# Output stored in two parts: an early plain store and adding transfers from GpSimd in the last stage

**Trace summary.** How to read it: one execution, slowest core, us unless ns; L and a number is a source line. 1 busy time by engine, 2 the same in 40 slices (tenths; PEclk the granted TensorE clock), 3 DMA queues, 4 the chain that set the end, 5 groups by cost and what they waited for, 6 DMA issues and landing times. The chain is left out here.

```text
span 831.6 us, 9656 instructions
## 1 busy us (share of the span) xinstructions
PE 604.0 (73%) x2406; PEld 373.9 (45%) x2406; DVE 605.0 (73%) x1167; ACT 322.8 (39%) x662; POOL 288.0 (35%) x257
## 2 busy tenths in 40 slices
PE   3377758998974356666657489998577994999960
PEld 3122224554531234343433234443276463999960
DVE  7499949999970487778786489999488753455535
ACT  2254541444433133322332255554255221455530
POOL 4143345899973000000000011010032574466650
PEclk9999978999995578887887789999855897899995
DMA  5292043433420522243000000000010012233216
GB/s 151 73 174 59 0 151 102 122 119 114 127 76 0 177 89 89 89 140 100 0 0 0 26 13 26 13 0 0 26 52 0 20 51 62 77 97 98 73 40 202
DMA packets 70798, 58.82 MB, mean 71 GB/s; under 512 B 7425, under 2 KB 59105, under 8 KB 70753
## 3 DMA queue, kind: packets, MB, share of 16 engines
q1 hardware_dynamic: 51344, 44.59, 18.2%
q10 hardware_dynamic: 16336, 7.39, 4.9%
q0 software_dynamic: 3072, 6.31, 2.3%
HBM read 38.83 MB, written 14.73 MB: 64 GB/s over the span
## 5 line engine op out<-in xcount | busy, mean ns | idle before, releaser
L169 POOL TENSOR_TENSOR s_n_rstd<-s_n_ve,s_n_half 128x4 f32<-128x4 f32 x32 | 34.0, 1061 | 253.4 <-DVE s_n_ve L165 253.4
L1917 POOL DMA_INDIRECT routed_rows_dram<-s_o,s_token x64 | 61.2, 957 | 47.0 <-issue 30.0
L846 DVE TENSOR_TENSOR_SCAN s_state<-arena,psum 128x1024 f32<-128x1024 f32 x32 | 73.1, 2283 | 0.8
L1830 PE MATMUL psum<-s_xT,s_w 128*128 128x128 f32 x512 | 69.5, 280 | 0.1
L790 PE MATMUL psum<-s_prod,centre 128*128 128x512 f32 x128 | 63.9, 623 | 3.7 <-POOL s_prod L719 3.6
L1830 PEld LDWEIGHTS psum<-s_xT,s_w 128*128 128x128 f32 x512 | 63.9, 196 | 0.5 <-DVE s_w L1892 0.5
L1077 PE MATMUL psum<-gu,s_hqT 128*128 128x352 f32 x64 | 36.8, 668 | 36.5 <-DVE s_hid L1142 30.2
L719 POOL TENSOR_TENSOR s_prod<-s_rs,s_state 128x1024 f32<-128x1024 f32 x24 | 56.9, 2372 | 16.2 <-DVE s_state L846 14.0
L1306 PE MATMUL psum<-s_us,w_bc 128*128 128x512 f32 x128 | 60.0, 616 | 2.4 <-ACT s_th L1426 2.4
L623 PE MATMUL psum<-s_mixed,w 128*128 128x512 f32 x80 | 44.7, 693 | 16.1 <-DVE s_mixed L539 16.1
L768 PE MATMUL psum<-s_upper,pick 128*128 128x512 f32 x80 | 40.4, 506 | 15.5 <-DVE s_state L846 9.0
(11 more groups left out here) (234 smaller groups left out, 1445.4 us busy)
## 6 DMA issues: line engine op xcount, KB each, us to landing
s_rs<-r_rows_dram SPq DMA_DIRECT2D x48, 256.0 KB, 3.5
s_xs<-X SPq DMA_DIRECT2D x18, 256.0 KB, 2.3
s_xt<-sorted_rows_dram SPq DMA_DIRECT2D x8, 516.0 KB, 4.1
arena<-L_ffn_routed_gate_w_dram SPq DMA_DIRECT2D x8, 512.0 KB, 3.9
arena<-n_L_ffn_routed_up_w_dram SPq DMA_DIRECT2D x8, 512.0 KB, 4.8
arena<-L_ffn_routed_down_w_dram SPq DMA_DIRECT2D x16, 256.0 KB, 5.3
sorted_rows_dram<-empty ACTq DMA_DIRECT2D x1, 2128.5 KB, 28.6
s_x<-in_L_attn_x_dram SPq DMA_DIRECT2D x8, 256.0 KB, 3.0
```

Source lines behind the costliest of these rows:

```text
L846: dve.tensor_tensor_scan(flat(st[:, g % 3]), flat(decay[:, g // NQ % 2]), flat(V[g % 2]), 0.0, ALU.mult, ALU.add).then_inc(s_st, 1)
L1830: mm = pe.matmul(GU[n % 4][:, c * P:(c + 1) * P], w[:, n % 2, c * P:(c + 1) * P], xT[:, n % 2, :], start=True, stop=True)
L1917: pool.indirect_dma_start(routed_rows, bass.IndirectOffsetOnAxis(ap=token[:, g % 2, n % GROUP:n % GROUP + 1], axis=0), o[:, n % RING, :], ...
```

**Old kernel.**

| what | before |
|---|---|
| time, median of 3 runs | 831.77 us |
| time of the profiled execution | 833.36 us |
| its span | 831.6 us |
| last scatter issue begins | 805.42 us |
| first load of the last stage is issued | 814.28 us |
| first multiply of the last stage | 816.95 us |
| last add ends | 828.37 us |
| VectorE busy over the span | 605.0 us (73%) |
| GpSimd busy over the span | 288.0 us (35%) |
| software-made DMA queue (GpSimd) | 3072 packets, 6.31 MB |

**Task.**

```python
# second feed-forward part, x is (4096, 128) after reshape
shared_out = swiglu(h, shared_gate_w, shared_up_w, shared_down_w)
topk_ids   = argmax(h @ gate_w)               # one of 32 experts for each token
hs         = h * sigmoid(max(h @ gate_w))[:, None]
routed_out = swiglu(hs sorted by expert, that expert's weights), put back in token order
out        = x + gb * (shared_out + routed_out)
```

**Change tried.**

`xtok`, with x and the gated shared part, is stored to the output once, by one transfer from SyncE's queue behind the first two loads of `experts_run`; SyncE waits for it at that stage's end. In `finish` VectorE only multiplies each block by the gate, in place. GpSimd then sends each block to the output with an adding transfer (`accum_op=ALU.add`), eight of 256 KB, and waits for all eight. The adds on VectorE and the stores on ScalarE's queue are gone.

```diff
@@ experts_run
+        s_base = sem("shared_part_stored")
...
                 load(0)
                 load(1)
+                sp.dma_start(out.rearrange("b (h p) d -> p (b h) d", p=P), xtok[:].rearrange("p (t d) -> p t d", d=D)).then_inc(s_base, 16)
                 for g in range(NGROUP - 2):
                     sp.wait_ge(s_xt, g * GROUP + GROUP)
                     sp.sem_inc(s_turned, 1)
                     sp.wait_ge(s_tok, g + 1)
                     load(g + 2)
+                sp.wait_ge(s_base, 16)
@@ finish
                     dve.wait_ge(s_y[j], 16)
                     dve.tensor_tensor(four(y[:, blk(j)]), four(y[:, blk(j)]), g, ALU.mult).then_inc(s_scaled, 1)
-                    dve.wait_ge(s_scaled, j + 1)
-                    dve.tensor_tensor(xtok[:, blk(j)], y[:, blk(j)], xtok[:, blk(j)], ALU.add).then_inc(s_o, 1)
-
-            @block.scalar
-            def _(act):
+
+            @block.gpsimd
+            def _(pool):
                 for j in range(NB):
-                    act.wait_ge(s_o, j + 1)
-                    act.dma_start(ov[:, j * TILES:(j + 1) * TILES, :], tiles(xtok[:, blk(j)])).then_inc(s_stored, 16)
-                act.wait_ge(s_stored, NB * 16)
+                    pool.wait_ge(s_scaled, j + 1)
+                    pool.dma_start(ov[:, j * TILES:(j + 1) * TILES, :], tiles(y[:, blk(j)]), accum_op=ALU.add).then_inc(s_added, 16)
+                pool.wait_ge(s_added, NB * 16)
```

More of the change, by code:

```diff
@@ L1777, in _, with experts_run @@
                 pool.wait_ge(s_sc, NTILE * 16)
-def experts_run(nc, k, bank, experts, tile_expert, sorted_rows, routed_rows):
+def experts_run(nc, k, bank, experts, tile_expert, sorted_rows, routed_rows, xtok, out):
     ew = 2 * FI + 2 * D
@@ L1920, in _, with finish @@
                     pool.wait_ge(s_sc[r], NSLOT // RING * 16)
-def finish(nc, y, xtok, gate, routed_rows, out):
+def finish(nc, y, gate, routed_rows, out):
     with ExitStack() as ctx:
@@ L1928, in finish @@
         s_y = [sem(f"y_loaded{j}") for j in range(NB)]
-        s_scaled, s_o, s_stored = sem("scaled"), sem("out_ready"), sem("stored")
+        s_scaled, s_added = sem("scaled"), sem("added")
         ov = out.rearrange("b (h p) d -> p (b h) d", p=P)
@@ L1998, in program @@
         route(nc, k, bank, X, xtok, gate, hot, rows, slot, tile_expert, sorted_rows)
-        experts_run(nc, k, bank, arena, tile_expert, sorted_rows, routed_rows)
-        finish(nc, X, xtok, gate, routed_rows, out)
+        experts_run(nc, k, bank, arena, tile_expert, sorted_rows, routed_rows, xtok, out)
+        finish(nc, X, gate, routed_rows, out)
 _INS = ["L0_attn_x", "L0_attn_ddlerp_w", "L0_attn_mix_r", "L0_attn_mix_k", "L0_attn_mix_v", "L0_attn_mix_g",
```

**Forecast.** The prediction took DMA traffic to bound the last stage: 6.3 MB at about 340 GB/s, 18.5 us from 815 to 833.5, plus about 1 us of latency, gives 834.5 us, range 829 to 841.

**After the run.** The kernel now needs 0.94% more time.

The kernel takes 839.79 us (median of four, 838.37 to 840.89) against 831.77 us before (median of four): the ratio is 1.0094, with a 95% interval of 1.0077 to 1.0112, so 6.4 to 9.3 us more. The profiled execution took 838.37 us, the shortest of its four, with a span of 836.6 us.

The account below looks back on a forecast made before the run.

Parts of the forecast that it names:

- the last stage is bound by the DMA engines and VectorE's saving is worth little: Last stage: DMA engines are full from 820 to 826 us, so removing eight adds, 5.5 us of VectorE, gains little.
- an adding transfer costs about twice its bytes: Last stage: an adding transfer must also read the output it adds to, 2.1 MB more, making 6.3 MB in all.
- The other side that the prediction named: Last stage: adds at plain-store pace, issue near 1 us, end at 829.3 us; chance of faster by over 0.2%: 0.21.
- the transfers end 19 us after the first load, and the kernel 1 us later: Last stage: 6.3 MB at about 340 GB/s from 815 ends at 833.5, with about 1 us of latency at 834.5.
- the sum: Last stage: loads, stores and the add's reads, 6.3 MB at about 340 GB/s, 18.5 us, plus about 1 us latency.
- the early store hides with under 0.5 us of harm: Expert stage: a 2.1 MB store, about 7 us of DMA, hides at low engine share; under 0.5 us harm to scatters.
- GpSimd as the issuer sets a floor of 8 to 10 us that gains almost nothing: Last stage: eight GpSimd issues take 8 to 10 us or more from 817.6; last transfer landed at 829 to 831.
- both low terms: Last stage's 18.5 us of transfers plus about 1 us latency, and the expert stage's early store, under 0.5 us harm.

**Why the prediction was right in its direction and too small in its size.**

The main cause: adding transfers moved 182 GB/s, where plain stores to the same places moved 345 from ScalarE's queue and 279 to 295 from GpSimd's, in a stage whose limit is the DMA engines. With everything else kept and only the add taken out of GpSimd's transfers (the output then lacks x and the shared part), the kernel took 833.06 us (1.0017 of the kernel before), against 839.79 us (1.0094) with it; the last stage fell from 23.3 to 16.95 us.

- **That the last stage is bound by the DMA engines and VectorE's saving is worth little: right.** Eight adds of 0.69 us went away, 5.5 us of busy time on the chain that ended last. With plain stores from ScalarE's queue in the adding transfers' place the stage took 16.67 us where it had taken 17.32, so they were worth about 0.65 us. Before the change the engines were already full between 820 and 826 us, at 306 to 345 GB/s, and the same 4.2 MB still had to be loaded and stored.
- **That an adding transfer costs about twice its bytes: right in size, the reason only argued.** The prediction charged 2.1 MB more for the output that is read to be added to, so 4.2 MB at 340 GB/s, 12.4 us for the adding transfers, 6.2 us of it for the read. Taking the add out gave 6.3 us of the stage back. The adding transfers' own pace was 182 GB/s: 2.1 / 0.182 = 11.5 us, against 6.1 us at the 345 GB/s of plain stores alone. With the add in runs of 2 KB it was 206 GB/s, the stage took 21.9 us and the kernel 836.55, so by the traces the price hangs mostly on the bytes (4.9 of 6.3 us); by the times, whose intervals are wide, it is about half. The other side that the prediction named, adding at the pace of a plain store with an end at 829.3 us, didn't come; plain stores themselves took 833.06. The Trainium skill, "DMA: Bandwidth & Descriptors", section "Rules for kernel authors", says that the accumulate reads its destination and writes it later. The lower pace agrees with such a read, but the profile's HBM count doesn't show it: 38.83 MB read with and without the add. That the add itself is slow isn't ruled out.
- **That the transfers end 19 us after the first load, and the kernel 1 us later: here the sum was too small, by 3 us.** The prediction took the full 340 GB/s from 815 us on, so 18.5 us, and an end 20.2 us after the first load at 814.28. The stage took 23.3 us. Two sizes were wrong. The stage starts slowly (193 GB/s from 814 to 816 us, 287 and 282 in the next two stretches of 2 us), as nothing goes out before the first load has landed and been multiplied, and GpSimd's first issue is at 817.02; why loads and the first adds together move no more up to 820 isn't shown. The data ended at about 834.0, 20.7 us after the first load. And the end is later: from the last half microsecond with more than 60 GB/s to the end of the span it is 2.6 us, where 1 us had been put. Two stretches of the kernel after show it (us, busy times, TensorE clock, DMA share, GB/s):

```profile
833.50:834.00 0.50, 0.00 (x0) 0.00 (x0) 0.00 (x0) 0.00 (x0) 0.00 (x0) 0.50 0.56 69
834.00:834.50 0.50, 0.00 (x0) 0.00 (x0) 0.00 (x0) 0.00 (x0) 0.00 (x0) 0.50 0.11 13
```

Neither size is the add's. The same sum without the add's 6.2 us gives 14.0 us from the first load to the end, but that stage took 17.3 us before and 16.7 to 17.0 us with plain stores in the adds' place. So the sum, built from bytes at the full pace, credited the removed adds of VectorE with 3.3 us, though the prediction itself said that they are worth little; put beside the kernel before, it would have been seen to be 3 us short.

- **That the early store hides with under 0.5 us of harm: wrong.** The expert stage took 99.28 us from its first cast to its last scatter issue, against 98.22, and 1.0 to 1.9 us more than before in all five kernels that have the early store (one trace of each). With the early store alone the kernel took 1.0015 (1.0001 to 1.0029) of the time before, about 1.2 us. The prediction read the room for the store from the stretch from 712 to 720 us, where the DMA engines' share was 0.05 to 0.27; but the store moves between 703 and 712 us, right behind the stage's first two loads, which in the kernel before already held the engines at 0.97 from 704 to 708. The harm isn't at the scatters, where it was looked for, but at the start of the stage: there TensorE turns x for the second time 1.5 to 1.6 us after the first and not 0.86, while the DMA engines move up to 348 GB/s. What in that step the store delays wasn't tried.
- **That GpSimd as the issuer sets a floor of 8 to 10 us that gains almost nothing: right as a floor, and not the limit.** Its eight issues took 1.41 + 9.19 = 10.6 us with the add, but ended 8.6 us before the end of the span, with the DMA engines full after them. As plain stores they took 0.75 us each, and GpSimd and ScalarE's queue came out 0.1 us apart (833.06 and 832.99 us).

Together: 3 us too little in the last stage and about 1 us for the early store. The prediction said 2.7 us slower, 834.5 us; the ratio gives 7.8 us (6.4 to 9.3), and the two stages in the traces 5.9 + 1.1 = 7.0 us. The measured time lies at the upper end of the range of 829 to 841 us, because both low terms erred the same way; the price of the add itself was met in size.

**What to carry to other kernels.**

Before moving an addition from a compute engine into the transfer, ask what bounds the stage: here the adds took 5.5 us of VectorE but only 0.65 us of the time, and the DMA engines, which were the limit, paid 6 us for them. Price an adding transfer at about twice a plain one, as measured here, unless a trace of your own says otherwise. Hold a sum of bytes and pace against the kernel that you already have before you trust it for the next: this one was 3 us short there. An early store that looks as if it fitted into idle DMA time cost about a microsecond here, as it fell on the start of a stage; read the stretch in which it will really run.

**What the runs showed of the hardware.**

- With adding transfers in rows of 512 bytes the DMA engines' share reads 1.45 at 182 GB/s; with plain stores in the same rows, 1.15 at 345; with adding in runs of 2 KB, 1.14 at 206. So the share doesn't tell how much is moved; the GB/s beside it does.
- GpSimd's plain store of the same 2.10 MB took 640 packets (q0 3712 less the 3072 of the scatters), the adding one 4224 in rows of 512 bytes and 1152 in runs of 2 KB. The issue goes with them: 0.75 us, 1.30 us and more, 0.86 to 1.06 us.
- The time from the last half microsecond of more than 60 GB/s to the end of the span was 1.1 us before (hardware queue) and 2.6 us after; with plain stores it was 2.3 us from GpSimd and 1.7 us from ScalarE's queue, and with adding in runs of 2 KB 2.7 us. The Trainium skill, "DMA: Bandwidth & Descriptors", section "Anatomy of one DMA — SWDGE (gpsimd) path", puts the fixed cost of a GpSimd transfer at about 2.0 us and most of it at the wait for the write's receipt. The 2.3 to 2.7 us of GpSimd's transfers lie near that figure; no run here separates the receipt from the rest.
